# Cross attention on one core: score products of 64 rows in pairs, masks added by 32x32 blocks of the identity

## The chip, the cores and the metric

The kernel runs on one core of a Trainium2 chip. The metric is the device time of one execution in microseconds (us); of several runs the median is taken. The core has TensorE (PE in the profile: matmuls, its weight loads apart as PEld), VectorE (DVE), ScalarE (ACT), GpSimd (POOL) and SyncE (SP), which starts the DMAs. Each engine works through a queue of its own in order; the queues are tied together by semaphores.

## What is computed

A layer of cross attention with 16 heads of 8 columns and a mask, and behind it a mixture of experts. The attention, cut to its core (`L` is 512 queries in each of 4 batches, `Lk` 154 keys, `D` 128):

```python
q = (Q @ Wq.T + bq).reshape(Bq, Lq, 16, 8).transpose(0, 2, 1, 3)
k = (K @ Wk.T + bk).reshape(Bq, Lk, 16, 8).transpose(0, 2, 1, 3)
v = (V @ Wv.T + bv).reshape(Bq, Lk, 16, 8).transpose(0, 2, 1, 3)
scores = jnp.einsum('bhqd,bhkd->bhqk', q, k) / jnp.sqrt(8)
scores = jnp.where(mask == 0, -jnp.inf, scores)
out = jnp.einsum('bhqk,bhkd->bhqd', softmax(scores), v)
out = out.transpose(0, 2, 1, 3).reshape(Bq, Lq, D) @ Wo.T + bo
```

Then `x + out` is normalized, each token goes to its best 2 of 16 experts and through a shared layer, and the results are added.

## The kernel before

**Stages.** A prologue loads and normalizes (0 to some 29 us), attention follows (to some 203 us), the shared layer overlaps its end, and 48 expert tiles run from 230 to 350 us. The change touches attention and the constants that it uses.

**Attention.** `batch(b)` exists on every engine and has four steps `g`, one for each group of four heads; all is unrolled, and the order on each engine is written out by hand. A step works on group `m` = 4b + g and prepares the next groups. On TensorE:

- `keys` and `queries` project the group after the next into bank `Q_`. ScalarE (`k_hi`, `q_hi`) and VectorE (`key_stack`, `q_stack`) make stacks of them: 128 rows hold four copies of the 32 columns of four heads, of which three carry the parts of a split (a high part, a high part and a rest) that keep the product exact. Rows 96 to 127 of `qs` hold the row maxima.
- GpSimd (`key_stacks`) makes of the key stack one copy for each head, `ks`, in which the rows of the other heads are zero and one of the rows 96 to 99 is one; `ksl` holds its last columns.
- `score_rows(m, q)` (L1073): scores with 128 queries on the partitions and 2 x 154 keys along the row, two heads in bank `KS_` and two in `KS_ + 1`. For each bank a product of the whole 128x128 identity with the mask `mq_b` and a product of 96 rows. VectorE (`row_max`) reduces each bank to the negative maxima in `mpad`. Four `q` make a group. The first bank is written again when its own last reduction is done.
- `turn_max` (L1085) transposes `mpad`, and ScalarE (`q_max_rows`) puts it into rows 96 to 127 of `qs`, so that the next product subtracts the maxima by itself.
- `scores(m, t)` (L1097): scores with keys on the partitions and 512 queries along the row. t = 0 has the last 26 keys of all four heads at once, t = 1 to 4 have 128 keys of one head each; each is a mask product and a score product into bank `ST_ + n % 2`. ScalarE (`exponent`) takes the exponential into `pf`.
- `weighted(m, t)` (L1112) multiplies with the values; t = 1 to 4 write 32 partitions each of bank `O_`. `turn_out` transposes the result for VectorE's `normalize`.

The order of a step on TensorE is: scores 2, keys, rows 1, scores 3, rows 2, scores 4, rows 3, queries, `turn_max`, weighted 0, `turn_out`, scores 0 and 1 of the next group, weighted 1 to 4, rows 0 of the group after it. Some steps have more: `rank_rows` or `values` and `turn_batch` ahead of scores 3, `project` and `turn_normed` ahead of scores 4, `logits` at the end. On VectorE a step has `row_max` 1, `key_stack`, `row_max` 2, `row_max` 3, `q_stack`, `normalize`, `row_max` 0, with the steps of routing (`pick`, `slots`, `gates`) between them.

`reach(engine, semaphore, b, per, k)` waits for b * per + k.

Of the kernel before, what the change touches and what calls it, by code (L numbers as in the profile page):

```python
# [25 lines left out]
P = 128  # L26
# [4 lines left out]
NG, HG = 4, 4  # L31
NE, H = 16, 256
# [17 lines left out]
C_SELM = 130  # L50
C_SELO = 134
# [58 lines left out]
def build(nc, x, ctx_t, wq, wk, wv, wo, mask_q, mask_k, mask_kl, bias_cols, bv_rows, bo_rows, bs_rows, wg,  # L110
          b_rows, w_shared, w_up, w_down, consts, out):
    stack = ExitStack()
    with stack:
# [48 lines left out]
        mq_b, mk_b, mkl_b = sa("mq_b", [P, QT, SK], BF16), sa("mk_b", [P, S], BF16), sa("mkl_b", [32, S], BF16)  # L162
        wq_hi, wq_lo = sa("wq_hi", [P, NG * P], F32R), sa("wq_lo", [P, NG * P], F32R)
# [4 lines left out]
        vx, vl = sa("vx", [P, NH, 32]), sa("vl", [P, NG, HG, 32])  # L168

# [13 lines left out]
        ks, ksl = sa("ks", [P, NH, SKP], F32R), sa("ksl", [P, NG, HG, 32], F32R)  # L183
# [122 lines left out]
        def _(dve):  # L306
# [223 lines left out]
            def key_stack(b, m):  # L530
                reach(dve, k_part_done, b, 4, m + 1)
                reach(dve, ks_done, b, 16, 4 * m - 4)
# [251 lines left out]
        def _(pool):  # L784
            def key_stacks(b, m):

                reach(pool, k_stack_done, b, 4, m + 1)
                reach(pool, st_mm, b, 20, 5 * m + 5 - 20)
                for j in range(HG):
                    pool.tensor_scalar(ks[:, HG * (m % 4) + j, :], k_stack[:, m % 2, :],  # L790
                                       cst[:, C_SELM + j:C_SELM + j + 1],
                                       cst[:, C_SELO + j:C_SELO + j + 1], ALU.mult, ALU.add).then_inc(ks_done, 1)

                reach(pool, ks_done, b, 16, 4 * m + 4)
                pool.tensor_copy(ksl[:, m % 4, :, :],
                                 ks[:, HG * (m % 4):HG * (m % 4) + HG, P:SKP].bitcast(F32)).then_inc(ksl_done, 1)
# [70 lines left out]
        def _(act):  # L867
# [78 lines left out]
            def batch(b):  # L946
                last = b == B - 1
                for g in range(NG):
                    next1, next2 = not last or g + 1 < NG, not last or g + 2 < NG
                    exponent(b, g, 0)  # L950
                    exponent(b, g, 1)
                    if g == 0 and b >= 2:
                        gate_exp(b - 2)
                    if next2:
                        k_hi(b, g + 2)
                    if g or b:
                        outputs(b, g - 1)
                    if g == 1 and b:
                        turned_outputs(b, -1)
                    exponent(b, g, 2)  # L960
                    if g == 1 and not last:
                        context_high(b, 1)
                    exponent(b, g, 3)
                    if g == 2 and b:
# [5 lines left out]
                    exponent(b, g, 4)  # L970
# [67 lines left out]
        def _(pe):  # L1038
# [33 lines left out]

            def score_rows(b, m, q):  # L1073

                reach(pe, qs_done, b, 4, m + 1)
                reach(pe, ks_done, b, 16, 4 * m + 4)
# [20 lines left out]
            def scores(b, m, t):  # L1097

                n, g = 5 * m + t, m % 4
                reach(pe, exp_done, b, 20, n - 1)  # L1100
                o = ps[:, ST_ + n % 2, :]
                if t == 0:
                    pe.matmul(o, repb[:, :, :], mkl_b[:, :], start=True, stop=False)
                    reach(pe, qmax_done, b, 4, m + 1)
                    reach(pe, ksl_done, b, 4, m + 1)
                    lhs = ksl[:, g, :, :]
                else:
                    pe.matmul(o, identb[:, :], mk_b[:, :], start=True, stop=False)
                    lhs = ks[:, HG * g + t - 1, 0:P]
                pe.matmul(o, lhs, qs[:, g, :], start=False, stop=True).then_inc(st_mm, 1)  # L1110

            def weighted(b, m, t):  # L1112
# [9 lines left out]
                else:  # L1122
                    j = t - 1
# [63 lines left out]
            def batch(b):  # L1187
                last = b == B - 1
                for g in range(NG):
                    next1, next2 = not last or g + 1 < NG, not last or g + 2 < NG  # L1190
                    scores(b, g, 2)
# [17 lines left out]
                    scores(b, g, 4)  # L1209
# [37 lines left out]
            scores(0, 0, 0)  # L1247
            scores(0, 0, 1)
# [126 lines left out]
def constants():  # L1375
# [5 lines left out]
    c[:, C_MQ] = p // 32 == 1  # L1381
    c[:, C_MK] = p // 32 == 2
    for j in range(HG):
        c[:, C_SELM + j] = (p < 96) & ((p % 32) // DK == j)
        c[:, C_SELO + j] = p == 96 + j
# [81 lines left out]
```

## Time and profile before

| | us |
|---|---|
| median of 3 runs | 364.6 (364.32 to 366.34) |
| profiled execution | 364.53 |
| its span in the profile | 362.6 |
| TensorE busy | 294.2 (81%) |
| VectorE busy | 214.0 (59%) |
| ScalarE busy | 160.8 (44%) |
| GpSimd busy | 125.9 (35%) |
| granted TensorE clock, mean | 0.969 |

The profile is of one execution. Its matmul durations contain what a product needs to pass through and overlap with the next one's, so the cost of a matmul in a row of them is read from start to start. In a line of the timeline the square bracket gives the idle time of the engine ahead of the group and what ended it.

### The profile page before, as it was taken

To read this page: it belongs to the slowest core of one execution; us is meant where nothing else is said; L and a number is where in the kernel's file an instruction comes from. 1 tells how busy PE (TensorE), PEld (TensorE's weight loads), DVE (VectorE), ACT (ScalarE), POOL (GpSimd) and SP (SyncE) were. 2 spreads that over 40 slices of the span, in tenths; PEclk is the share of its full clock that TensorE was granted. 3 is DMA by queue.
4 is the path that set the end of the run, shared out by engine and by line. 5 is a ranking of instruction groups with operands and counts; after the bars stand their busy time and mean duration, and the time that the engine had idled before them with its cause. 6 is when DMAs were issued, how large, how long until landed. Compare 5 with 4: busy or idle time off the path is not lost.

```text
span 362.6 us, 6285 instructions
## 1 busy us (share of the span) xinstructions
PE 294.2 (81%) x1866; PEld 213.2 (59%) x1882; DVE 214.0 (59%) x714; ACT 160.8 (44%) x319; POOL 125.9 (35%) x204
## 2 busy tenths in 40 slices
PE   0147998999998999989969888588799999999910
PEld 0035555556465565645635567476698888988800
DVE  7867856654757777567942686463355535445515
ACT  1322664456754558635654462522144415334300
POOL 0333332122122235352460007162045555555540
PEclk9999999999999999999996999899999999999985
DMA  7990000000000000000010001026277787777327
GB/s 277 336 401 28 2 0 1 2 0 4 0 0 2 0 4 22 24 15 2 8 51 2 0 1 47 15 67 184 73 221 203 202 244 210 217 216 210 93 85 299
DMA packets 22176, 34.14 MB, mean 94 GB/s; under 512 B 2944, under 2 KB 11872, under 8 KB 22016
## 3 DMA queue, kind: packets, MB, share of 16 engines
q1 hardware_dynamic: 19584, 28.46, 26.0%
q0 software_dynamic: 2560, 5.28, 4.2%
q8 instruction: 16, 0.26, 0.3%
q14 instruction: 16, 0.13, 0.1%
HBM read 24.21 MB, written 9.52 MB: 93 GB/s over the span
## 4 chain that ended last, share of the span: by engine, by line
PE 62%; DVE 17%; ACT 5%; issue 5%; DMA 3%; another core or an unknown queue 3%; SPq 1%; POOL 1%; POOLq 0%; DVEq 0%; ACTq 0%
PE ps L1340 7%; PE ps L1334 6%; DVE mpad L548 6%; PE ps L1352 6%; PE ps L1110 5%; PE ps L1081 4%; PE ps L1124 4%; PE ps L1082 4%; PE ps L1041 4%; PE ps L1043 3%; PE ps L1120 3%; PE ps L1267 3%; PE ps L1042 3%; PE ps L1094 3%
## 5 line engine op out<-in xcount | busy, mean ns | idle before, releaser
L548 DVE TENSOR_REDUCE mpad<-ps 128x2 f32<-128x308 f32 x128 | 55.4, 473 | 39.0 <-PE ps L1082 34.7
L862 POOL DMA_INDIRECT result_rows<-yo,dest x48 | 45.9, 957 | 55.7 <-DVE yo L764 45.7
L790 POOL TENSOR_SCALAR ks<-k_stack,cst 128x160 fp32r<-128x160 f32 x64 | 29.8, 479 | 100.3 <-DVE k_stack L533 100.3
L927 ACT ACTIVATE pf<-ps 128x512 f32<-128x512 f32 x80 | 46.4, 597 | 20.3 <-PE ps L1124 10.6
L755 DVE SCALAR_TENSOR_TENSOR e_h<-ps,wu,e_s 128x128 f32<-128x128 f32 x96 | 29.1, 345 | 38.4 <-PE ps L1340 29.4
L1028 ACT ACTIVATE e_s<-ps,wu 128x128 f32<-128x128 f32 x96 | 29.0, 368 | 50.1 <-PE ps L1334 48.0
L828 POOL DMA_INDIRECT slot_rows<-xr,slot x32 | 31.2, 976 | 47.6 <-DVE slot L457 39.1
L1082 PE MATMUL ps<-ks,qs 96*128 96x308 f32 x128 | 46.3, 417 | 0.0
L1081 PE MATMUL ps<-mq_b,identb 128*128 128x308 bf16 x128 | 38.8, 308 | 5.2 <-DVE mpad L548 3.5
L1110 PE MATMUL ps<-qs,ks 128*128 128x512 f32 x64 | 37.4, 586 | 2.3 <-ACT pf L927 0.9
L1352 PE MATMUL ps<-wd,e_h 128*128 x192 | 32.6, 292 | 0.0
L1081 PEld LDWEIGHTS ps<-mq_b,identb 128*128 128x128 bf16 x128 | 12.5, 97 | 33.6 <-issue 26.9
L1334 PE MATMUL ps<-x_t,wu 128*128 128x128 f32 x192 | 29.5, 277 | 2.4 <-ACT x_t L1020 1.3
L1340 PE MATMUL ps<-x_t,wu 128*128 128x128 f32 x192 | 30.2, 280 | 1.5 <-DVE e_h L755 1.1
L1340 PEld LDWEIGHTS ps<-x_t,wu 128*128 128x128 f32 x192 | 25.3, 192 | 3.0 <-DVE e_h L755 2.9
L1334 PEld LDWEIGHTS ps<-x_t,wu 128*128 128x128 f32 x192 | 25.3, 192 | 2.9 <-issue 2.9
L914 ACT ACTIVATE q_part<-ps,mbq,cst 128x512 fp32r<-128x512 f32 x16 | 12.4, 777 | 31.1 <-PE ps L1043 31.1
L1082 PEld LDWEIGHTS ps<-ks,qs 96*128 96x128 f32 x128 | 26.1, 204 | 0.0
L1352 PEld LDWEIGHTS ps<-wd,e_h 128*128 128x128 f32 x192 | 25.2, 191 | 1.2
L994 ACT ACTIVATE f_s<-ps,vec 128x512 f32<-128x512 f32 x16 | 10.9, 687 | 27.4 <-PE ps L1043 18.1
L683 DVE SCALAR_TENSOR_TENSOR f_h<-ps,vec,f_s 128x512 f32<-128x512 f32 x16 | 11.9, 746 | 14.9 <-ACT f_s L994 8.0
L1041 PE MATMUL ps<-x_hi,w 128*128 128x512 f32 x32 | 14.0, 437 | 7.1 <-DVE f_h L683 7.1
(196 smaller groups left out, 580.4 us busy)
## 6 DMA issues: line engine op xcount, KB each, us to landing
wu<-w_up SPq DMA_DIRECT2D x48, 258.0 KB
slot_rows<-zero SPq DMA_DIRECT2D x1, 3120.0 KB, 18.5
xg<-slot_rows SPq DMA_DIRECT2D x12, 260.0 KB
wd<-w_down SPq DMA_DIRECT2D x1, 2048.0 KB, 11.5
xo<-result_rows SPq DMA_DIRECT2D x4, 512.0 KB, 5.4
xs<-x SPq DMA_DIRECT2D x1, 1024.0 KB, 4.8
out<-xs SPq DMA_DIRECT2D x4, 256.0 KB, 2.4
w_raw<-w_shared SPq DMA_DIRECT2D x2, 384.0 KB, 7.2
```

What stands on the lines that cost most here:

```text
L548: dve.tensor_reduce(mpad[:, m % 2, q, 96 + 2 * a:98 + 2 * a], ps[:, KS_ + a, 0:2 * SK].rearrange("p (c k) -> p c k", c=2), AX.X, ALU.max, ...
L755: dve.scalar_tensor_tensor(out=e_h[:, n % RH, cols], in0=ps[:, B_ + n % 2, cols], scalar=wu[:, n % RW, 2 * H + 2 + c:2 * H + 3 + c], in1=e ...
L790: pool.tensor_scalar(ks[:, HG * (m % 4) + j, :], k_stack[:, m % 2, :], cst[:, C_SELM + j:C_SELM + j + 1], cst[:, C_SELO + j:C_SELO + j + 1 ...
L828: pool.indirect_dma_start(out=slot_dram[:, :], out_offset=bass.IndirectOffsetOnAxis(ap=slot[:, k, t:t + 1], axis=0), in_=xr[k][:, t, :], i ...
L862: pool.indirect_dma_start(out=result_dram[:, :], out_offset=bass.IndirectOffsetOnAxis(ap=dest[:, n:n + 1], axis=0), in_=yo[:, n % 4, :], i ...
L927: act.activation(pf[:, n % RP, :], ps[:, ST_ + n % 2, :], ACT.Exp, scale=DK ** -0.5).then_inc(exp_done, 1)
L1081: pe.matmul(o, identb[:, :], mq_b[:, q:q + 1, :].to_broadcast([P, 2, SK]), start=True, stop=False)
L1082: pe.matmul(o, qs[0:96, m % 4, P * q:P * q + P], ks[0:96, h:h + 2, 0:SK], start=False, stop=True).then_inc(smax_mm, 1)
L1110: pe.matmul(o, lhs, qs[:, g, :], start=False, stop=True).then_inc(st_mm, 1)
L1334: last = pe.matmul(ps[:, A_ + n % 2, P * c:P * c + P], wu[:, n % RW, P * c:P * c + P], rows, start=True, stop=True)
L1340: last = pe.matmul(ps[:, B_ + n % 2, P * c:P * c + P], wu[:, n % RW, H + P * c:H + P * c + P], rows, start=True, stop=True)
L1352: last = pe.matmul(o, e_h[:, n % RH, P * c:P * c + P], wd[:, bass.ds(e, 1), D * c:D * c + D].rearrange("p a n -> p (a n)"), start=False, s ...
```

## The change

- A stack has two halves of 64 rows now. Rows 0 and 1 of a half are for maxima, then come 3 copies of 8 rows for each of two heads. Heads 0 and 1 of a group are in the lower half, 2 and 3 in the upper one. `ks` has two copies of a group instead of four (in copy `i`, head `i` of each half is left), and GpSimd makes two of them and `ksl` with a mask for the halves.
- `score_rows` adds the masks of both banks by eight products of 32x32 blocks of the identity, then makes two products of 64 rows, one for each bank. It waits once, for all reductions of the `q` before.
- `scores` becomes `last_scores` (t = 0, as before) and `pair_scores(m, i)`, which makes the scores of two heads in the same manner. The masks for blocks that cross between the halves are read from `mq_r` and `mk_r`, copies of the masks with their halves exchanged, made in the prologue.
- `q_max_rows` is two activations of two rows each instead of one of 32.
- The order on TensorE is: pair 0, keys, rows 1 (with `rank_rows`, `values`, `turn_batch`), rows 2, pair 1 (with `project`, `turn_normed`), rows 3, queries, `turn_max`, weighted 0, `turn_out`, last scores of the next group, weighted 1 to 4, rows 0. On ScalarE `outputs` stands ahead of exponent 1, `k_hi` behind exponent 2, `q_hi` and `q_max_rows` behind exponent 4. The heads are taken in the order 0, 2, 1, 3.

```diff
+HALF = P // 2
+ORDER = (0, 2, 1, 3)
+        mq_r, mk_r = sa("mq_r", [P, QT, SK], BF16), sa("mk_r", [P, S], BF16)
+        ksl = sa("ksl", [P, NG, HG, 32], F32R)
-        ks, ksl = sa("ks", [P, NH, SKP], F32R), sa("ksl", [P, NG, HG, 32], F32R)
+        ks = sa("ks", [P, 2 * NG, SKP], F32R)
...
                 last = dve.tensor_scalar(dst, src, 0.0, MASKED, ALU.is_equal, ALU.mult)
+            link(last)
+            for a in range(2):
+                to, of = slice(HALF * a, HALF * a + HALF), slice(HALF - HALF * a, P - HALF * a)
+                dve.tensor_copy(mq_r[to, :, :], mq_b[of, :, :])
+                last = dve.tensor_copy(mk_r[to, :], mk_b[of, :])
             last.then_inc(consts_done, 1)
...
-                    dve.tensor_reduce(mpad[:, m % 2, q, 96 + 2 * a:98 + 2 * a],
+                    dve.tensor_reduce(mpad[:, m % 2, q, HALF * a:HALF * a + 2],
...
-                for j in range(HG):
-                    pool.tensor_scalar(ks[:, HG * (m % 4) + j, :], k_stack[:, m % 2, :],
-                                       cst[:, C_SELM + j:C_SELM + j + 1],
-                                       cst[:, C_SELO + j:C_SELO + j + 1], ALU.mult, ALU.add).then_inc(ks_done, 1)
...
+                for i in range(2):
+                    pool.tensor_scalar(ks[:, u + i, :], k_stack[:, m % 2, :], cst[:, C_SELM + i:C_SELM + i + 1],
+                                       cst[:, C_SELO + i:C_SELO + i + 1], ALU.mult, ALU.add).then_inc(ks_done, 1)
...
-                act.activation(qs[96:128, m % 4, :], ps[96:128, M_, :], ACT.Copy).then_inc(qmax_done, 1)
+                for a in range(2):
+                    rows = slice(HALF * a, HALF * a + 2)
+                    last = act.activation(qs[rows, m % 4, :], ps[rows, M_, :], ACT.Copy)
+                last.then_inc(qmax_done, 1)
...
+            def add_masks(o, masks, of):
+
+                for high in (1, 0):
+                    for a in range(2):
+                        for c in (2 * high, 2 * high + 1):
+                            r = (c + 2 * a) % 4
+                            rows, cols = slice(32 * r, 32 * r + 32), slice(32 * c, 32 * c + 32)
+                            pe.matmul(o[a][cols], identb[rows, rows], of(masks[a], rows), start=True, stop=False)
+
             def score_rows(b, m, q):
...
+                reach(pe, max_done, b, 32, 8 * m + 2 * q)
+                add_masks(o, (mq_b, mq_r), lambda v, rows: v[rows, q:q + 1, :].to_broadcast([32, 2, SK]))
+                u = 2 * (m % 4)
                 for a in range(2):
-                    reach(pe, max_done, b, 32, 8 * m + 2 * q + a - 1)
-                    o = ps[:, KS_ + a, 0:2 * SK].rearrange("p (c k) -> p c k", c=2)
-                    h = HG * (m % 4) + 2 * a
-                    pe.matmul(o, identb[:, :], mq_b[:, q:q + 1, :].to_broadcast([P, 2, SK]), start=True, stop=False)
-                    pe.matmul(o, qs[0:96, m % 4, P * q:P * q + P], ks[0:96, h:h + 2, 0:SK],
+                    half = slice(HALF * a, HALF * a + HALF)
+                    pe.matmul(o[a], qs[half, m % 4, P * q:P * q + P], ks[half, u:u + 2, 0:SK],
                               start=False, stop=True).then_inc(smax_mm, 1)
...
+            def pair_scores(b, m, i):
+
+                n, g = 5 * m + 1 + 2 * i, m % 4
+                o = [ps[:, ST_ + (n + a) % 2, :] for a in range(2)]
+                reach(pe, exp_done, b, 20, n)
+                add_masks(o, (mk_b, mk_r), lambda v, rows: v[rows, :])
+                for a in range(2):
+                    half = slice(HALF * a, HALF * a + HALF)
+                    pe.matmul(o[a], ks[half, 2 * g + i, 0:P], qs[half, g, :], start=False, stop=True).then_inc(st_mm, 1)
...
-                    scores(b, g, 2)
+                    pair_scores(b, g, 0)
...
-                    scores(b, g, 3)
                     if next1:
                         score_rows(b, g + 1, 2)
+                    pair_scores(b, g, 1)
...
-                    scores(b, g, 4)
...
-                        scores(b, g + 1, 0)
-                        scores(b, g + 1, 1)
+                        last_scores(b, g + 1)
```

## Rows read from the trace of the kernel before

**Rows 1.** Page: engines, slices, granted clock, one costly group (busy, mean ns, idle)

```profile
PE 294.2 (81%) x1866; PEld 213.2 (59%) x1882; DVE 214.0 (59%) x714; ACT 160.8 (44%) x319; POOL 125.9 (35%) x204
...
PE   0147998999998999989969888588799999999910
PEclk9999999999999999999996999899999999999985
...
L790 POOL TENSOR_SCALAR ks<-k_stack,cst 128x160 fp32r<-128x160 f32 x64 | 29.8, 479 | 100.3 <-DVE k_stack L533 100.3
```

**Rows 2.** Timeline: start us, length us, operation; starts of turn_max (L1094)

```profile
43.96 0.66 PE L1094 MATMUL ps<-cst,mpad 128*128 128x128 f32 x4
...
72.64 0.66 PE L1094 MATMUL ps<-cst,mpad 128*128 128x128 f32 x4
...
81.67 0.66 PE L1094 MATMUL ps<-cst,mpad 128*128 128x128 f32 x4
...
178.04 0.66 PE L1094 MATMUL ps<-cst,mpad 128*128 128x128 f32 x4 [0.28 <-DVE mpad L548]
```

**Rows 3.** Timeline of TensorE behind turn_max, and one score product later

```profile
73.13 1.02 PE L1120 MATMUL ps<-pf,vl 128*128 128x512 f32 x2
73.99 0.60 PE L1136 MATMUL ps<-cst,o_s 128*128 128x128 f32 x4
74.52 0.39 PE L1103 MATMUL ps<-mkl_b,repb 32*128 32x512 bf16 x1
74.84 0.50 PE L1110 MATMUL ps<-qs,ksl 128*128 128x512 f32 x1
75.18 0.39 PE L1108 MATMUL ps<-mk_b,identb 128*128 128x512 bf16 x1
...
75.73 1.07 PE L1124 MATMUL ps<-pf,vx 128*32 128x512 f32 x8
76.73 0.30 PE L1081 MATMUL ps<-mq_b,identb 128*128 128x308 bf16 x1
...
77.02 0.31 PE L1081 MATMUL ps<-mq_b,identb 128*128 128x308 bf16 x1
...
88.12 0.38 PE L1108 MATMUL ps<-mk_b,identb 128*128 128x512 bf16 x1
...
88.57 0.31 PE L1081 MATMUL ps<-mq_b,identb 128*128 128x308 bf16 x1
```

**Rows 4.** Timeline of TensorE and VectorE around the last row maxima of a step

```profile
71.54 0.30 PE L1081 MATMUL ps<-mq_b,identb 128*128 128x308 bf16 x1
...
71.72 0.86 DVE L548 TENSOR_REDUCE mpad<-ps 128x2 f32<-128x308 f32 x2 [0.23 <-PE ps L1082]
```

**Rows 5.** Timeline of TensorE, first 0.015 us of the narrow weighted products

```profile
117.73 0.63 PE L1124 MATMUL ps<-pf,vx 128*32 128x512 f32 x3
```

**Rows 6.** Timeline of ScalarE: the copy of the turned maxima (L920)

```profile
37.04 0.59 ACT L920 ACTIVATE qs<-ps 32x512 fp32r<-32x512 f32 x1 [2.95 <-PE ps L1094]
```

**Rows 7.** Timeline of TensorE: its wait for an exponential

```profile
97.60 0.58 PE L1110 MATMUL ps<-qs,ks 128*128 128x512 f32 x1 [0.87 <-ACT pf L927]
```

**Rows 8.** Timeline of VectorE between two reductions of a step with picks

```profile
110.27 0.21 DVE L380 TENSOR_REDUCE m<-lg 128x4 f32<-128x64 f32 x1
...
112.17 0.86 DVE L548 TENSOR_REDUCE mpad<-ps 128x2 f32<-128x308 f32 x2
```

**Rows 9.** Timeline of ScalarE in the last step: two exponentials

```profile
199.82 1.09 ACT L927 ACTIVATE pf<-ps 128x512 f32<-128x512 f32 x2 [0.79 <-PE ps L1110]
```

**Rows 10.** Chain of waits: start us, us, what; the prologue

```profile
19.73 0.33 DVE mkl_b L519
20.08 0.45 ACT c_hi L933
```

**Rows 11.** The longest wait of TensorE, and the stretch behind it with its clock

```profile
191.20 1.11 PE L1094 MATMUL ps<-cst,mpad 128*128 128x128 f32 x4 [2.82 <-DVE mpad L548]
...
191.20:196.80 5.60, 5.60 (x14) 2.87 (x14) 1.09 (x3) 2.82 (x5) 0.00 (x0) 0.52 0.01 3
```

More of the change, by code:

```diff
@@ L50 @@
 C_SELM = 130
+C_HALF = 132
 C_SELO = 134
@@ L788, in key_stacks @@
                 reach(pool, st_mm, b, 20, 5 * m + 5 - 20)
-                for j in range(HG):
-                    pool.tensor_scalar(ks[:, HG * (m % 4) + j, :], k_stack[:, m % 2, :],
-                                       cst[:, C_SELM + j:C_SELM + j + 1],
-                                       cst[:, C_SELO + j:C_SELO + j + 1], ALU.mult, ALU.add).then_inc(ks_done, 1)
-                reach(pool, ks_done, b, 16, 4 * m + 4)
-                pool.tensor_copy(ksl[:, m % 4, :, :],
-                                 ks[:, HG * (m % 4):HG * (m % 4) + HG, P:SKP].bitcast(F32)).then_inc(ksl_done, 1)
+                u = 2 * (m % 4)
+                for i in range(2):
+                    pool.tensor_scalar(ks[:, u + i, :], k_stack[:, m % 2, :], cst[:, C_SELM + i:C_SELM + i + 1],
+                                       cst[:, C_SELO + i:C_SELO + i + 1], ALU.mult, ALU.add).then_inc(ks_done, 1)
+                reach(pool, ks_done, b, 8, 2 * m + 2)
+                full = [P, 2, 2, 32]
+                pool.tensor_tensor(ksl[:, m % 4, :, :].rearrange("p (a i) k -> p a i k", a=2),
+                                   ks[:, u:u + 2, P:SKP].bitcast(F32).unsqueeze(1).to_broadcast(full),
+                                   cst[:, C_HALF:C_HALF + 2].unsqueeze(2).unsqueeze(3).to_broadcast(full),
+                                   ALU.mult).then_inc(ksl_done, 1)
             def context_low(b):
@@ L950, in batch @@
                     exponent(b, g, 0)
-                    exponent(b, g, 1)
                     if g == 0 and b >= 2:
                         gate_exp(b - 2)
+                    if g or b:
+                        outputs(b, g - 1)
+                    exponent(b, g, 1)
+                    exponent(b, g, 2)
                     if next2:
                         k_hi(b, g + 2)
-                    if g or b:
-                        outputs(b, g - 1)
                     if g == 1 and b:
                         turned_outputs(b, -1)
-                    exponent(b, g, 2)
                     if g == 1 and not last:
@@ L963, in batch @@
                     exponent(b, g, 3)
+                    exponent(b, g, 4)
                     if g == 2 and b:
@@ L1071, in values @@
                 last.then_inc(v_mm, 1)
+            def add_masks(o, masks, of):
[5 more added lines that the diff above has]
+                            pe.matmul(o[a][cols], identb[rows, rows], of(masks[a], rows), start=True, stop=False)
             def score_rows(b, m, q):
                 reach(pe, qs_done, b, 4, m + 1)
-                reach(pe, ks_done, b, 16, 4 * m + 4)
-                for a in range(2):
-                    reach(pe, max_done, b, 32, 8 * m + 2 * q + a - 1)
-                    o = ps[:, KS_ + a, 0:2 * SK].rearrange("p (c k) -> p c k", c=2)
-                    h = HG * (m % 4) + 2 * a
-                    pe.matmul(o, identb[:, :], mq_b[:, q:q + 1, :].to_broadcast([P, 2, SK]), start=True, stop=False)
-                    pe.matmul(o, qs[0:96, m % 4, P * q:P * q + P], ks[0:96, h:h + 2, 0:SK],
+                reach(pe, ks_done, b, 8, 2 * m + 2)
+                o = [ps[:, KS_ + a, 0:2 * SK].rearrange("p (c k) -> p c k", c=2) for a in range(2)]
+                reach(pe, max_done, b, 32, 8 * m + 2 * q)
+                add_masks(o, (mq_b, mq_r), lambda v, rows: v[rows, q:q + 1, :].to_broadcast([32, 2, SK]))
+                u = 2 * (m % 4)
+                for a in range(2):
+                    half = slice(HALF * a, HALF * a + HALF)
+                    pe.matmul(o[a], qs[half, m % 4, P * q:P * q + P], ks[half, u:u + 2, 0:SK],
                               start=False, stop=True).then_inc(smax_mm, 1)
@@ L1095, in turn_max, with last_scores @@
                 last.then_inc(mt_mm, 1)
-            def scores(b, m, t):
-                n, g = 5 * m + t, m % 4
+            def last_scores(b, m):
+                n, g = 5 * m, m % 4
                 reach(pe, exp_done, b, 20, n - 1)
                 o = ps[:, ST_ + n % 2, :]
[L1102 to L1110, printed above, removed]
+                pe.matmul(o, repb[:, :, :], mkl_b[:, :], start=True, stop=False)
+                reach(pe, qmax_done, b, 4, m + 1)
+                reach(pe, ksl_done, b, 4, m + 1)
+                pe.matmul(o, ksl[:, g, :, :], qs[:, g, :], start=False, stop=True).then_inc(st_mm, 1)
+            def pair_scores(b, m, i):
[6 more added lines that the diff above has]
+                    pe.matmul(o[a], ks[half, 2 * g + i, 0:P], qs[half, g, :], start=False, stop=True).then_inc(st_mm, 1)
             def weighted(b, m, t):
@@ L1122, in weighted @@
                 else:
-                    j = t - 1
+                    j = ORDER[t - 1]
                     last = pe.matmul(ps[32 * j:32 * j + 32, O_, :], vx[:, HG * g + j, :], pf[:, n % RP, :],
@@ L1246, in _ @@
             pe.wait_ge(xlo_done, B)
-            scores(0, 0, 0)
-            scores(0, 0, 1)
+            last_scores(0, 0)
             score_rows(0, 1, 0)
@@ L1380, in constants @@
     c[:, C_ID:C_ID + P] = np.eye(P)
[L1381 to L1385, printed above, removed]
+    row = p % HALF - 2
+    data = (row >= 0) & (row < 6 * DK)
+    c[:, C_MQ] = data & (row // DK % 3 == 1)
+    c[:, C_MK] = data & (row // DK % 3 == 2)
+    for i in range(2):
+        c[:, C_SELM + i] = data & (row // (3 * DK) == i)
+        c[:, C_SELO + i] = p % HALF == i
+        c[:, C_HALF + i] = p // HALF == i
     c[:, C_EPS] = EPS
@@ L1411, in stacked @@
     def stacked(w):
-        return np.tile(np.asarray(w).T.reshape(D, NG, 1, 32), (1, 1, 4, 1)).reshape(D, NG * P)
+        w = np.asarray(w).T.reshape(D, NG, 2, 2, 1, DK)
+        rows = np.zeros((D, NG, 2, HALF), w.dtype)
+        rows[..., 2:2 + 6 * DK] = np.tile(w, (1, 1, 1, 1, 3, 1)).reshape(D, NG, 2, 6 * DK)
+        return rows.reshape(D, NG * P)
     def stacked_bias(v):
-        return np.tile(np.asarray(v).reshape(NG, 1, 32), (1, 4, 1)).reshape(NG, P).T
+        v = np.asarray(v).reshape(NG, 2, 2, 1, DK)
+        rows = np.zeros((NG, 2, HALF), v.dtype)
+        rows[..., 2:2 + 6 * DK] = np.tile(v, (1, 1, 1, 3, 1)).reshape(NG, 2, 6 * DK)
+        return rows.reshape(NG, P).T
     def halves(w):
```

3 lines of the change are left out of this document (1 added, 2 removed).

## The prediction

> **What bounds the kernel now.** The page came first [rows 1]: TensorE is busy 81% of the span and nine tenths or more of nearly every slice from 35 to 180 us, at a granted clock of nine tenths or more, which is the upper of its two levels, 2.4 GHz. This is the attention stage, the only one that the change touches; behind it come the shared layer and the experts, whose code stays as it is. The starts of `turn_max` beat time there: one step of `batch` on TensorE is the distance between two of them. From 43.96 to 178.04 lie 13 such steps, 134.1 us; a light one, without the work that only some steps have, is 72.64 to 81.67, 9.03 us [rows 2]. Last, the timeline of TensorE inside a step, start to start, since the recorded durations overlap [rows 3]. There TensorE is issue bound: `turn_max` 0.49, the first `weighted` 0.86, `turn_out` 0.53, then four short gaps. The reader should see that VectorE's row maxima are nearly hidden: two reductions take 0.86 [rows 4], TensorE writes the first bank again while the second one is being reduced, and a score product stands between any two `score_rows`. The same holds for ScalarE, which waits for TensorE between exponentials. So at present any gain of TensorE is a gain, as long as it doesn't bring the maxima out of hiding.
>
> **Terms.** A 308-column mask with its product takes 0.29 (76.73 to 77.02), so 0.145 a stream; 512 columns take 0.45 a pair (88.12 to 88.57), so 0.225. Going from the 32-row mask `mkl_b` to a full product costs 0.32 instead of 0.225: 0.10 for the change of form. Into the 128x32 products of `weighted` it is 75.18 to 75.73, 0.55 against 0.45: 0.10. Out of them, 1.00 against the 0.86 of two full passes: 0.14, with their stagger. I take 0.10 for every change between full, 64-row and 32x32 forms; between the two narrow forms no row exists, so the bounds are 0 and 0.14. After a change the weights are not loaded ahead: the product on `ksl` takes 0.33, 0.11 more than its stream. All from [rows 3]. Of the four column tiles of `weighted` three start within 0.015 us [rows 5] and eight passes take 1.00 together, so narrow tiles do run side by side here. For eight mask products I take 0.05 of stagger, and 0.03 for loading 32 columns (a quarter of the 0.11).
>
> **Part 1, `score_rows`.** Removed: four streams, 0.58. Added: change of form 0.10, load 0.03, masks 0.145 with stagger 0.05, change 0.10, load 0.11 (both halves at once), both products together 0.145. That is 0.68, or 0.58 where TensorE has waited before and the first change is hidden. Bounds: 0.29, if neither change, loads nor stagger show (two streams), and 0.83, if the masks need two rounds.
>
> **Part 2, `pair_scores`.** Removed: 0.90 for two heads. Added by the same list with 0.225: 0.84; bounds 0.45 and 1.07. Leaving a narrow form costs `keys` and `queries` 0.10 each. So the halved products pay for the changes of form and little more.
>
> **Part 3, the waits, which is where the time goes.** Before, the first half of `score_rows(q)` needed only the first reduction of q-1. Now all masks stand ahead of both products, and the wait is for `8 * m + 2 * q`: both reductions. Besides, `scores(3)` stood between rows 1 and rows 2, and now nothing does in a light step. From a start of `score_rows` to the next one's earliest start it is its length, 0.18 until VectorE starts (the first product's stream had ended at 71.54, where the next mask's starts; VectorE started at 71.72), 0.86 of reductions and 0.06 back (end 72.58, `turn_max` 72.64) [rows 2, 4]: 1.10 beyond the length. Everything behind that wait on TensorE's queue stands too: `pair_scores(1)`, hence exponentials 3 and 4, `queries` and `turn_max`.
>
> A light step from `turn_max` = 0: 0.49 + 0.86 + 0.53 + 0.32 + 0.34 + 0.10 + 1.00 = 3.64 [rows 3] (the second score product ahead of `weighted` is gone, its change of form stays). Rows 0 end at 4.22, pair 0 at 5.06, `keys` (three loads of 0.11, and 0.10) near 5.46. Rows 1 run to 6.14; rows 2 can't start before 7.24, a wait of 1.10, and end at 7.82; pair 1 ends at 8.66, but rows 3 wait until 8.92 and end at 9.50; `queries` are covered; `turn_max` at 10.60. Against 9.03: 1.6 more. `k_hi` now follows exponentials 1 and 2, and `key_stack` is ready near 7.5, before reduction 2 at 8.0: nothing. `q_max_rows` becomes two activations of 512 columns, 0.59 each [rows 6] whatever their partitions; they end near 12.4 and the product on `ksl` comes at 12.8: nothing in a step, 0.5 at the start. GpSimd makes two copies of 160 columns fewer; it waits for VectorE 100 us in all [rows 1], so nothing. `outputs` moves ahead into an idle place of ScalarE.
>
> **The sum.** Thirteen steps of 10.60 are 137.8. Missing `turn_out` in the first: -0.53. `turn_batch`, `values` (6 loads, 0.66) and `rank_rows` fall into the wait of 1.10 at no cost. `project` (8 x 0.11 = 0.88) lies behind pair 1 and moves rows 3 by 0.83, three times: 2.5. Twice the ScalarE wait of 0.87 stays [rows 7] and `turn_normed` adds 0.38: 2.5. Twice `logits` (12 x 0.11 = 1.30) and VectorE's picks, 110.27 to 112.17, 1.90 of work between reductions 1 and 2 where 0.82 is free [rows 8]: 2 x 2.4 = 4.8. Together 147.1, which is 13.0 over 134.1. The step after them at their mean, 1.0. The last step has two rounds of pair 0.84, 0.18, two exponentials 1.09 [rows 9], 4.3 in all, where 0.45, 0.18, three exponentials left of five and a hand-over made about 2.6: 1.7. The prologue: four copies (64 partitions by 512 or 616 elements) and a wait behind `mkl_b`, which the chain shows directly ahead of ScalarE's `c_hi` [rows 10]. The nearest row is that cast, 0.33 for 512; the bounds are 0.15 and 0.45 each, and with 0.3 it is 1.2. Four rounds of rows with less cover: 1.0 (0 to 2); the second activation 0.5; step 0, three rounds of 1.68 and a start of 1.3 where 4.4 were (from the first exponential to 43.96): 2.0. The prologue is 4.7. The sum is 13.0 + 1.0 + 1.7 + 4.7 = 20.4. The profiled execution took 364.5 (span 362.6 and 1.9 around it), as good as the median of 364.6. So 385.
>
> **Rivals.**
> *Cheap changes.* If changing between the narrow forms costs nothing and leaving them neither, a light step is 9.96, 0.64 less: 16 x 0.64 = 10 off, 375. The two full-form rows speak against it, though a narrow tile may empty faster than a full one.
> *Masks in two rounds.* Each strip of 32 rows serves two masks. If these take turns, rows grow by 0.145 four times and pair 0 by 0.225, 0.8 a step, 13 in all: 398. The four column tiles of `weighted`, which share all rows, speak against it [rows 5].
> *Masks one by one.* Four masks in four different row strips write one bank. If they can't do so at once, rows grow by 3 x 0.145 and a pair by 3 x 0.225: 2.4 a step, 38 in all, 423. No row of before has two row strips on one bank, so 0.08 stays for it. The Trainium skill has such a rule, "TensorEngine Tiling (Array Packing)", section "Restrictions and Gotchas": different row tiles cannot access the same bank at the same time. By that rule it is this case. The Trainium skill's page "TensorE: Matmul & The Clock Gate", section "Part 3: Packing small matmuls", gives 16 tiles of 32x32 a speedup of 10.6, but with one bank for each row of tiles; no run here shows either.
> *Faster.* TensorE hides changes, loads and stagger behind its streams: `score_rows` 0.29, pair 0.45. Then the light step is 9.1, no dearer than before, and the steps with extra work gain, since that work fills the waits: `project` steps 0.9 to 1.1 each, `logits` steps 0.8. Over 13 steps this is -7.8, the prologue and the last steps give back 3.4: 360. It decides from a `score_rows` below some 0.36. For it speaks that full-form loads are hidden now; against it every change of form in [rows 3].
> *The clock.* After the wait of 2.8 us before 191.20 the granted clock was 0.52, 1.2 GHz, for the next 5.6 us [rows 11]. A wait of 0.9 before 97.60 did not lower it. If the new waits of 1.1 did so in half of the steps, some 7 us of streams would double in 8 of them: 440.
>
> **Chances.** Forecast 385: 0.48. Cheap changes 0.17, two rounds 0.14, one by one 0.08, faster 0.08, clock 0.05. The range 368 to 402 holds the first three and takes in the bounds of the copies and the prologue. A measurement here tells about 0.5%, 1.8 us: faster 0.08, within 0.03, slower 0.89.
>
> **What would show it.** `turn_max` to `turn_max` near 10.6 in a light step; before rows 2 an idle TensorE of about 1.0 released by `mpad`, in most steps; from a mask's start to the second product's end of stream 0.6 to 0.7; ScalarE and VectorE no busier but for the copies. I'd be wrong if rows 2 start right behind rows 1, if the masks' starts are far apart (rounds), or if the granted clock leaves 1.00 between 50 and 180 us.

## The result

The changed kernel takes 411.97 us (median of 10 runs, 410.95 to 413.71); the kernel before took 368.52 in 10 runs (364.32 to 370.89). The ratio is 1.123, 95% interval 1.119 to 1.128; it leaves out three runs of before that were over 1.5% above its fastest. The change is slower by 12%, where 385 us with a range of 368 to 402 was forecast. The direction was right, the size was not.

| | before | after |
|---|---|---|
| profiled execution, us | 364.53 | 413.93 |
| span | 362.6 | 412.1 |
| TensorE busy | 294.2 | 330.8 |
| VectorE busy | 214.0 | 215.8 |
| ScalarE busy | 160.8 | 169.9 |
| GpSimd busy | 125.9 | 112.5 |
| mean granted clock | 0.969 | 0.876 |

The page of after, engines and slices; these lines answer to [rows 1]:

```profile
PE 330.8 (80%) x2458; PEld 220.1 (53%) x2458; DVE 215.8 (52%) x718; ACT 169.9 (41%) x335; POOL 112.5 (27%) x172
...
PE   0167889898979999889999498868879998999930
...
PEclk9999997687895787958769769998999999999985
```

The third line is the news: between 60 and 250 us the granted clock falls again and again, where before it fell once. The beat of a step, as in [rows 2], from the timeline of TensorE (start, length, operation); the second number doubles as a clock, 0.66 at the upper level and 1.05 at the lower one:

```profile
51.64 1.06 PE L1121 MATMUL ps<-cst,mpad 128*128 128x128 f32 x4
...
90.58 1.05 PE L1121 MATMUL ps<-cst,mpad 128*128 128x128 f32 x4
...
102.68 1.06 PE L1121 MATMUL ps<-cst,mpad 128*128 128x128 f32 x4
...
115.13 0.66 PE L1121 MATMUL ps<-cst,mpad 128*128 128x128 f32 x4
...
224.31 0.66 PE L1121 MATMUL ps<-cst,mpad 128*128 128x128 f32 x4
```

The thirteen steps from 51.64 to 224.31 last 172.7 us where 134.1 were: 38.6 of the 49.5 us. Another 7.7 us stand ahead of them (51.64 against 43.96), 3.9 in the step after them (17.05 against 13.16). Behind the last `turn_max` it is nearly as before (170.7 us against 171.4). One step of TensorE, from its timeline, as in [rows 3]:

```profile
94.88 0.41 PE L1109 MATMUL ps<-ks,qs 64*128 64x308 f32 x2
95.23 0.39 PE L1097 MATMUL ps<-mk_b,identb 32*32 32x512 bf16 x2
95.23 0.39 PE L1097 MATMUL ps<-mk_r,identb 32*32 32x512 bf16 x2
...
95.56 0.50 PE L1142 MATMUL ps<-qs,ks 64*128 64x512 f32 x2
96.00 0.34 PE L1058 MATMUL ps<-c_hi,wk_hi 128*128 128x160 f32 x1
...
96.49 0.30 PE L1097 MATMUL ps<-mq_b,identb 32*32 32x308 bf16 x2
...
96.74 0.41 PE L1109 MATMUL ps<-ks,qs 64*128 64x308 f32 x2
98.20 0.30 PE L1097 MATMUL ps<-mq_b,identb 32*32 32x308 bf16 x2 [1.04 <-DVE mpad L559]
...
98.46 0.63 PE L1109 MATMUL ps<-ks,qs 64*128 64x308 f32 x2
99.02 0.61 PE L1097 MATMUL ps<-mk_b,identb 32*32 32x512 bf16 x2
```

All eight masks start within 0.02 us (not all of their lines are shown), a `score_rows` takes 0.25 to its products, and the wait of 1.04 for the maxima stands ahead of rows 2, released by `mpad`, as forecast. From rows 1 to rows 2 it is 1.71 us (1.78 in the forecast). Then, at 98.5, the same product lasts 0.63 instead of 0.41 and the next masks 0.61 instead of 0.39: the clock has fallen. The stretches of this step, with the granted clock as third number from the end:

```profile
98.25:105.25 7.00, 7.00 (x40) 3.65 (x41) 2.58 (x6) 3.04 (x5) 1.68 (x5) 0.51 0.01 4
105.25:114.00 8.75, 8.29 (x90) 4.39 (x88) 3.43 (x9) 4.67 (x9) 2.43 (x6) 1.00 0.00 0
```

Between 45 and 250 us the clock is at its lower level, 1.2 GHz, in eleven such stretches of 3.5 to 14 us, 86 us in all; before, once in this stage, for 7 us.

### The profile page after: what moved, and what is told of

The parts are those of the page before. It is cut to its first block, busy times and chain, and to the rows that moved or that the text cites. A ratio compares the mean times of both kernels' runs of the same rounds, so it can differ in the third digit from the quotient of the medians.

```text
span 412.1 us, 7441 instructions
## 1 busy us (share of the span) xinstructions
PE 330.8 (80%) x2458; PEld 220.1 (53%) x2458; DVE 215.8 (52%) x718; ACT 169.9 (41%) x335; POOL 112.5 (27%) x172
## 4 chain that ended last, share of the span: by engine, by line
PE 68%; DVE 13%; issue 5%; ACT 5%; another core or an unknown queue 3%; DMA 2%; SPq 1%; POOL 1%; POOLq 0%; DVEq 0%; ACTq 0%
PE ps L1097 7%; PE ps L1369 7%; PE ps L1109 6%; PE ps L1058 6%; DVE mpad L559 5%; PE ps L1152 5%; PE ps L1363 5%; PE ps L1381 5%; PE ps L1060 4%; PE ps L1059 4%; PE ps L1156 3%; PE ps L1121 3%; PE ps L1142 3%; PE ps L1296 3%
## 5 line engine op out<-in xcount | busy, mean ns | idle before, releaser
L944 ACT ACTIVATE pf<-ps 128x512 f32<-128x512 f32 x80 | 44.3, 595 | 72.9 <-PE ps L1142 52.5
L802 POOL TENSOR_SCALAR ks<-k_stack,cst 128x160 fp32r<-128x160 f32 x32 | 15.1, 480 | 155.1 <-DVE k_stack L544 155.1
L1097 PE MATMUL ps<-mq_b,identb 32*32 32x308 bf16 x256 | 23.5, 348 | 18.1 <-DVE mpad L559 17.3
L1109 PE MATMUL ps<-ks,qs 64*128 64x308 f32 x128 | 32.1, 498 | 0.0
L1097 PEld LDWEIGHTS ps<-mq_b,identb 32*32 32x32 bf16 x256 | 7.5, 91 | 40.8 <-issue 37.9
L1152 PE MATMUL ps<-pf,vl 128*128 128x512 f32 x32 | 25.1, 879 | 0.0
L1097 PE MATMUL ps<-mq_r,identb 32*32 32x308 bf16 x256 | 23.5, 350 | 0.0
L936 ACT ACTIVATE qs<-ps 2x512 fp32r<-2x512 f32 x32 | 18.8, 587 | 8.8 <-PE ps L1121 7.8
L1109 PEld LDWEIGHTS ps<-ks,qs 64*128 64x128 f32 x128 | 14.6, 224 | 12.1 <-issue 6.6
```

What stands on the lines that cost most here:

```text
L944: act.activation(pf[:, n % RP, :], ps[:, ST_ + n % 2, :], ACT.Exp, scale=DK ** -0.5).then_inc(exp_done, 1)
L1097: pe.matmul(o[a][cols], identb[rows, rows], of(masks[a], rows), start=True, stop=False)
L1109: pe.matmul(o[a], qs[half, m % 4, P * q:P * q + P], ks[half, u:u + 2, 0:SK], start=False, stop=True).then_inc(smax_mm, 1)
L1152: last = pe.matmul(ps[:, O_, :], vl[:, g, :, :], pf[:, n % RP, :], start=True, stop=False, skip_group_check=True)
```

## The experiments

Two questions: what do the waits and the narrow products cost by themselves, and which of them lowers the clock? All ratios are to the kernel before on the same chip. The expectations speak of three theories: idle (the waits alone lower the clock), narrow (the narrow products alone do) and, put up after the first runs and ahead of experiment 2 and of the last ones, joint (only both together do).

**1. The wait alone.** Everything wide, but with the waits and the order of the changed kernel.

```diff
                 for a in range(2):
-                    reach(pe, max_done, b, 32, 8 * m + 2 * q + a - 1)
...
+                reach(pe, max_done, b, 32, 8 * m + 2 * q)
...
-                    scores(b, g, 3)
                     if next1:
                         score_rows(b, g + 1, 2)
+                    scores(b, g, 3)
+                    scores(b, g, 4)
```

> The kernel before, with nothing narrow: full masks and full products, but score_rows waits for both reductions of the q before, nothing stands between rows 1 and rows 2, and TensorE and ScalarE follow the order of the changed kernel. Idle theory (the new wait of about 1 us ahead of rows 2 lowers TensorE's clock): the mean granted clock falls to about 0.88, the time is near 400 us. Narrow theory (products of 32x32 and of 64 rows count for little with the clock gate): the clock stays at 0.96 or more, and only the waits of 0.7 to 0.8 us a step are paid: 376 to 382 us.

Measured: 366.5 us, ratio 1.0005 (0.996 to 1.005), clock 0.971. A light step took 9.81 us instead of 9.03, as the forecast's way of adding says (a wait of 0.76 ahead of rows 2), but the thirteen steps only 137.8 instead of 134.1: in the steps with much routing work VectorE had been late before as well, and there the wait costs nothing new. Both theories' numbers were too high; the idle one is wrong by its clock.

**2. A longer wait, still wide.** The same with one useless reduction more.

```diff
+                if q == 1:
+                    reach(dve, smax_mm, b, 32, 8 * m + 2 * q + 1)
+                    dve.tensor_reduce(idle_out[:, :], ps[:, KS_, 0:2 * SK].rearrange("p (c k) -> p c k", c=2), AX.X, ALU.max)
```

> The kernel of e1_wait_alone (all products wide) with one more, useless, reduction on VectorE ahead of those of q = 1, so that TensorE waits some 1.25 us before rows 2 instead of 0.8: longer than the 1.04 us of the changed kernel. Idle theory with a threshold between 0.8 and 1.04 us of waiting: the clock falls, mean below 0.92, 385 us or more. Joint theory (the clock falls where TensorE's waits and narrow products come together): the clock stays above 0.96, and only the added 0.47 us in most steps is paid: 370 to 376 us.

Measured: 374.7 us, ratio 1.021 (1.012 to 1.031), mean clock 0.964. The first line is from the timeline of its TensorE, the second is the stage from 45 to 196 us in the view of windows:

```profile
84.16 0.29 PE L1085 MATMUL ps<-mq_b,identb 128*128 128x308 bf16 x1 [1.14 <-DVE mpad L552]
```

```profile
45.00:196.00 151.00, 135.02 (x771) 79.86 (x784) 100.83 (x314) 84.54 (x147) 49.58 (x114) 1.00 0.02 6
```

TensorE waited 1.14 us in this light step, longer than the 1.04 of the changed kernel, and up to 1.69 in others (before 63.55), and between 45 and 196 us the clock never left its upper level. Time and clock are what the joint theory expected. So among the products of the kernel before, waits of this length did not lower it.

**3. Narrow masks alone.** The order and the waits of before; the masks of the four 128-key scores by the blocks of the diagonal.

```diff
-                    pe.matmul(o, identb[:, :], mk_b[:, :], start=True, stop=False)
+                    for c in range(4):
+                        rows = slice(32 * c, 32 * c + 32)
+                        pe.matmul(o[rows], identb[rows, rows], mk_b[rows, :], start=True, stop=False)
```

> The kernel before with one thing narrow: the masks of the scores with 128 keys are added by the four 32x32 blocks of the diagonal, each product after them has all 128 rows, and order and waits are those of before. Changes of form cost about 0.35 us in each of four score products of a step: 1.4 us a step, some 22 in all. Idle theory: no wait is added, the clock stays at 0.96 or more, 386 to 394 us. Narrow theory: the clock falls below 0.93 and the time goes above 400 us. If four row strips cannot write one bank at once, the four mask blocks last 0.9 us instead of 0.25 and the time is above 420.

Measured: 375.1 us, ratio 1.025 (1.014 to 1.035), clock 0.965. The timeline of its TensorE:

```profile
80.61 0.39 PE L1110 MATMUL ps<-mk_b,identb 32*32 32x512 bf16 x4
80.93 0.50 PE L1112 MATMUL ps<-qs,ks 128*128 128x512 f32 x1
81.26 0.24 PE L1041 MATMUL ps<-c_hi,wk_hi 128*128 128x160 f32 x1
```

Four blocks in four row strips, all writing one bank, take 0.32 to the product behind them: a stream of 0.225 and the 0.10 of a change of form. They don't wait for the bank, so the rival with masks one by one falls. The one with two rounds is not tested here, since each strip has one mask; it falls by the trace of the changed kernel, where eight blocks, two in each strip, take 0.33 (95.23 to 95.56). The rule of the Trainium skill ("TensorEngine Tiling (Array Packing)", section "Restrictions and Gotchas") that different row tiles cannot access one bank at the same time does not hold for these blocks, which write different partitions of it. A mask with its product costs 0.65 instead of 0.45. I had expected 0.35 more each, and 386 to 394 us. The clock did not fall between 45 and 200 us.

**4. Wide masks in the changed kernel.** Its waits, order and 64-row products stay.

```diff
-                add_masks(o, (mq_b, mq_r), lambda v, rows: v[rows, q:q + 1, :].to_broadcast([32, 2, SK]))
+                for a in range(2):
+                    pe.matmul(o[a], identb[:, :], mq_b[:, q:q + 1, :].to_broadcast([P, 2, SK]), start=True, stop=False)
...
-                add_masks(o, (mk_b, mk_r), lambda v, rows: v[rows, :])
+                for a in range(2):
+                    pe.matmul(o[a], identb[:, :], mk_b[:, :], start=True, stop=False)
```

> The changed kernel, with the eight 32x32 mask products replaced by the two full 128x128 ones; 64-row products, order and waits as in the changed kernel. By the changed kernel's trace the full masks cost 0.15 us more per score_rows and 0.2 more per pair. Narrow theory (the mask blocks lower the clock): the clock comes back to 0.96, 392 to 398 us, faster than the changed kernel in spite of the longer streams. Idle theory: the waits are as long as before, the clock stays below 0.9, 420 to 432 us.

Measured: 401.2 us, ratio 1.092 (1.081 to 1.103), clock 0.938. Masks that take longer make the kernel faster than the changed one (1.123). TensorE's clock fell in four stretches of the stage (from 62.0, 75.75, 123.5 and 226.0, some 7 us each) instead of eleven; a light step at the upper level took 11.05, half a microsecond more than with blocks (10.52, experiment 5). So blocks are cheaper in themselves, and what they lose is lost with the clock. The time lies between the two expectations, nearer to the narrow one.

**5. Fillers.** The changed kernel with useless products into the free bank `T_` ahead of rows 2, in 12 of 15 steps; once full ones, once of four blocks of 32x32 side by side.

```diff
+                        if g != 1 or b == 0:
+                            reach(pe, on_done, b, 4, g - 1)
+                            for _ in range(3 if g == 3 else 5):
+                                pe.matmul(ps[:, T_, :], identb[:, :], mk_b[:, :], start=True, stop=True)
                         score_rows(b, g + 1, 2)
```

> The changed kernel, with three to five useless full 128x128 products of 512 columns (about 0.7 to 1.1 us) into a free bank ahead of rows 2, in 12 of the 15 steps; they fill the wait. Both theories let the clock rise, since TensorE is both less idle and wider: above 0.95 and 383 to 390 us, although TensorE has more to do. If the clock was not the cost of the change, it is 412 us or more.

> As with the full filler, but each useless product is made of four 32x32 blocks of the diagonal side by side: TensorE is as busy in time in the former wait, with a quarter of the cells. Idle theory: the same as with the full filler, clock above 0.95, 383 to 390 us. Narrow theory: the clock stays near 0.88, 410 to 416 us.

Measured: 396.3 us with full ones, ratio 1.079 (1.069 to 1.088), and 395.9 with narrow ones, ratio 1.076 (1.064 to 1.089), clock 0.931. The changed kernel gets 16 us faster by doing more, though not down to the 383 to 390 expected. The light step with narrow fillers, from the timeline of its TensorE:

```profile
89.74 0.30 PE L1097 MATMUL ps<-mq_b,identb 32*32 32x308 bf16 x2
...
90.33 1.26 PE L1240 MATMUL ps<-mk_b,identb 32*32 32x512 bf16 x20
91.45 0.30 PE L1097 MATMUL ps<-mq_b,identb 32*32 32x308 bf16 x2
```

Rows 1 to rows 2 is 1.71 again, so the fillers hide in the wait, and the step from 84.26 to 94.78 took 10.52 us: 10.60 was forecast, 12.10 is what the changed kernel took, with the same waits and the clock falling. With narrow fillers there is no wide product more than in the changed kernel, and in this step the clock stays up. But it still fell three times in the run, from 124.75, 176.0 and 213.5 us. A wait of 1.16 (before 212.43) stands ahead of the third; ahead of the first two there is none. The view of windows around the first one:

```profile
117.00:124.75 7.75, 7.69 (x60) 4.41 (x58) 3.85 (x9) 4.93 (x9) 0.00 (x0) 1.00 0.01 2
124.75:135.25 10.50, 10.50 (x70) 5.80 (x69) 5.70 (x18) 3.98 (x8) 1.68 (x5) 0.51 0.00 0
```

TensorE was busy 7.69 of the 7.75 us before, and the clock fell all the same. The first two falls are in steps with `logits`, whose twelve products of 16 columns start 0.11 apart. At the same place the changed kernel has two of its eleven stretches, from 139.25 and 193.75 us; ahead of the first TensorE was busy 6.73 of 6.75 us. In the kernel before and in experiments 1 to 3 the steps with `logits` kept the upper level. So with narrow products the clock did fall without a wait, in these steps; in the light step it fell behind the wait of 1.04 and stayed up where the wait was filled.

**6. Fillers everywhere.** Full ones, also ahead of pair 0 in every fourth step and in the first, and in the prologue.

```diff
+                    if g == 3 or (b == 0 and g == 0):
+                        reach(pe, on_done, b, 4, g - 1)
+                        fill(5)
                     pair_scores(b, g, 0)
```

> The changed kernel with useless full products in all of its longer gaps of TensorE: five ahead of rows 2 in 12 steps, five ahead of pair 0 in every fourth step (where it waits for an exponential) and in the first step, and eight in the prologue. If everything beyond the forecast of 385 us is the clock, the first step and the steps that still fell with the fillers before rows 2 alone recover too: mean clock above 0.95, 382 to 390 us, although TensorE does some 18 us of useless work. If the pairs cost more than the terms of the forecast, the clock recovers and the time stays at 394 us or more.

Measured: 395.9 us, ratio 1.083 (1.073 to 1.093), clock 0.956: the second outcome. But here the fillers ahead of pair 0 were not free. Fourth steps took 14.12 us, and the step of `values` in the first batch 12.50 where it was 10.86 with the narrow fillers of experiment 5, so they cost 1.6 us there. The clock fell once in the thirteen steps (from 113.0 us, behind a wait of 1.17), in a step of 13.57 that took 11.99 at the upper level in experiment 5. The thirteen steps took 154.2; less 1.64 in each of the three with fillers ahead of pair 0, and less 1.58 for that fall, they come to 147.7 us at the upper level, an estimate. The forecast had 147.1.

**7. The waits covered by work that has to be done.** The changed kernel, reordered.

```diff
+                    pair_scores(b, g, 1)
                     if next1:
                         score_rows(b, g + 1, 2)
-                    pair_scores(b, g, 1)
...
+                    if next2:
+                        queries(b, g + 2)
                     if next1:
                         score_rows(b, g + 1, 3)
-                    if next2:
-                        queries(b, g + 2)
+                    if g or b:
+                        turn_out(b, g - 1)
```

> The changed kernel, reordered on TensorE alone: pair 1 between rows 1 and rows 2, queries between rows 2 and rows 3, turn_out ahead of turn_max, so that the waits for the maxima are covered by work that has to be done. Idle theory: clock above 0.95, a light step near 9.8 us, 378 to 386 us. Narrow theory: the clock stays near 0.88, 398 to 405 us, since only the waits themselves are saved.

Measured: 404.3 us, ratio 1.104 (1.094 to 1.114), mean clock 0.926. Light steps at the upper level took 10.25, less than with any filler. New is a wait, in the steps where `turn_out` now stands ahead of `turn_max`. The waits of TensorE between 45 and 210 us:

```profile
PE ps L1168 <- DVE xs L586: 5.4, 3, 2.1
PE ps L1121 <- DVE mpad L559: 3.6, 8, 1.0
PE ps L1168 <- DVE x_lo L373: 3.3, 2, 1.6
```

`turn_out` (L1168) waits for `add_attention` and `batch_low`, up to 2.1 us, and behind three of these five waits (before 107.60, 121.17 and 158.26) the clock fell. This run does not tell the theories apart: it removed one wait and made another. The time lies in the range of the narrow theory (398 to 405 us), but the clock is not its 0.88.

**8. Without the masks of `score_rows`.** A softmax doesn't change with what is subtracted, so the maxima may be taken over all keys; the masks of the scores themselves stay. Once in the kernel before, once in the changed one.

```diff
-                    pe.matmul(o, identb[:, :], mq_b[:, q:q + 1, :].to_broadcast([P, 2, SK]), start=True, stop=False)
                     pe.matmul(o, qs[0:96, m % 4, P * q:P * q + P], ks[0:96, h:h + 2, 0:SK],
-                              start=False, stop=True).then_inc(smax_mm, 1)
+                              start=True, stop=True).then_inc(smax_mm, 1)
```

> The kernel before without the masks of score_rows: the maxima are then taken over all 154 keys instead of the allowed ones. A softmax is the same whatever is subtracted from a row, and the masks stay in scores(), so the output is that of the reference as long as no masked score is far above all others. 8 mask products of 0.145 us a step go, 1.16 us, and a step stays bound by TensorE's issue: 12 to 18 us off, 350 to 356 us. If the row maxima on VectorE are the bound instead: within 4 us of before.

> The changed kernel without the masks of score_rows (again the maxima are over all keys, nothing else changes). Each score_rows loses the eight blocks and a change of form: 0.60 becomes about 0.36 at the full clock, 1.0 us a step, 15 us in all, 396 us if the clock stays at 0.88. Joint theory: TensorE does still less, so the clock falls in more stretches, mean below 0.87, and part of the gain is lost: 398 to 406 us.

Measured: from before, 359.9 us, ratio 0.984 (0.974 to 0.993), faster than both kernels. From the changed one, 389.6, ratio 1.062 (1.053 to 1.071), clock 0.891. The first gained some 6 us where 12 to 18 were expected. A light step went from 9.03 to 8.68, not by 1.16, and the timeline of its TensorE says why. The first two lines are of the step before the light one, the last three of the light one:

```profile
71.64 0.70 PE L1081 MATMUL ps<-ks,qs 96*128 96x308 f32 x2 [0.21 <-DVE mpad L548]
...
73.03 0.70 PE L1081 MATMUL ps<-ks,qs 96*128 96x308 f32 x2 [0.23 <-DVE mpad L548]
...
78.45 0.55 PE L1081 MATMUL ps<-ks,qs 96*128 96x308 f32 x2
...
80.61 0.70 PE L1081 MATMUL ps<-ks,qs 96*128 96x308 f32 x2
81.32 0.39 PE L1107 MATMUL ps<-mk_b,identb 128*128 128x512 bf16 x1
```

TensorE now waits for the reductions, ahead of rows 2 and rows 3 and between their two products: rows 2 of the light step take 0.71 (80.61 to 81.32), where rows 0 take 0.40 (78.45 to the masks at 78.85). Even the kernel before stood only 0.35 us from this bound in a light step.

This run also has a fall of the clock with no narrow product more than before. The third line is from the view of windows:

```profile
155.10 0.70 PE L1081 MATMUL ps<-ks,qs 96*128 96x308 f32 x2 [1.35 <-DVE mpad L548]
...
156.94 0.91 PE L1093 MATMUL ps<-cst,mpad 128*128 128x128 f32 x4 [0.44 <-DVE mpad L548]
...
157.00:160.75 3.75, 3.75 (x11) 1.97 (x11) 1.89 (x8) 1.51 (x3) 1.78 (x2) 0.54 0.11 36
```

It is a step with `logits` again, with waits of 1.35 and 0.44 us behind their products. The like step before it had waits of 1.35 (before 112.95) and 0.43, and kept the upper level. So the joint theory, that only both together lower the clock, fails in both directions (here and in experiment 5). What stands is a matter of degree: waits, narrow products and, as it seems, the short products of `logits` all work against the upper level. That `logits` counts was not tried by itself, nor were the 64-row products. The second run did better than either theory: 22 us off where 6 to 16 were expected. Its clock is no lower than that of the changed kernel although TensorE has less to stream: eleven stretches again, but 68 us in them instead of 86. Why is left open.

## Why the prediction was wrong

*What bounds the kernel, and the terms.* Right. TensorE's issue bounds the stage, the stage alone changed. A change of form cost 0.10, eight masks ran side by side, and the loads of 64-row weights were exposed by 0.11. Stagger (0.05) and the load of the blocks (0.03) did not show, so `score_rows` took 0.60 instead of 0.68 and a pair 0.77 (95.23 to 96.00) instead of 0.84. Against the 0.58 and 0.90 of before the change gains 0.13 in a pair and nothing in `score_rows`.

*The waits.* Right in place and length, 1.04 for the forecast's 1.10. But "the waits, which is where the time goes" is only half true: with wide products the same order, with a wait of 0.76 in a light step, cost 3.7 us of profile in thirteen steps and nothing that the medians can tell (experiment 1). The rest of the 13.0 that I had put on them would be the changes of form, which lengthen the same chain from rows to rows; no run shows this part by itself.

*The sum.* 13.0 for the thirteen steps is 147.1 us, and 147.7 is the estimate from the filled runs for the upper clock level. That they agree so well is in part luck: the light step is right (10.52 against 10.60), the steps with `logits` come to some 12.5 where 13.0 was forecast, and others are up to 0.4 longer than forecast (11.00 for 10.60). In the changed kernel these steps took 172.7, so by this estimate 25 of the 29 us that the forecast lacks are the clock in them; the prologue with step 0 adds 3 (7.7 against 4.7). There TensorE stayed at the lower level until about 52 us by the lengths of its products, after 33 before; with fillers (experiment 6) it rose by 42.15, and step 0 ended 1.3 us earlier. The last steps differ by 0.5 in sum, by luck: 3.9 and -0.7 where 1.0 and 1.7 stood.

*The copies.* They took 1.05 us on the chain (1.2 in the sum), and yet cost nothing, which hides 1.2 of what the prologue took beyond its other terms: `keys` start at 22.64 in both kernels. These are VectorE and GpSimd of after, from the timeline:

```profile
19.91 0.32 DVE L529 COPY mq_r<-mq_b 64x616 bf16<-64x616 bf16 x1
...
20.68 0.28 DVE L530 COPY mk_r<-mk_b 64x512 bf16<-64x512 bf16 x1
...
21.61 0.89 POOL L815 TENSOR_TENSOR c_lo<-ctx_s,c_hi 128x288 fp32r<-128x288 f32 x1 [3.13 <-ACT c_hi L950]
22.64 0.47 PE L1058 MATMUL ps<-c_hi,wk_hi 128*128 128x160 f32 x1 [7.80 <-POOL c_lo L815]
```

GpSimd's `c_lo` took 0.89 us here and 1.80 in the kernel before, where it started at 20.70. What halved it was not tried.

*The step that failed* is the rival of the clock, at 0.05. I argued from waits alone: 0.9 us before 97.60 had not lowered the clock [rows 7], 2.8 before 191.20 had [rows 11], so 1.1 would not. For waits among the products of before this held, up to 1.69 in experiment 2. But a single wait was poor ground either way: in experiment 1 a longer one ahead of the last `turn_max` than that of [rows 11] was followed by no fall. The second line is from the view of windows:

```profile
197.04 0.66 PE L1094 MATMUL ps<-cst,mpad 128*128 128x128 f32 x4 [2.92 <-DVE mpad L548]
...
197.00:204.00 7.00, 6.73 (x39) 3.77 (x40) 2.70 (x10) 4.02 (x7) 0.00 (x0) 1.00 0.01 2
```

What the argument left out is that the change also makes the products around the waits narrow, while nearly every product of the trace of before was wide or, in `weighted`, four tiles wide. I had no row of narrow products with a wait behind them, so the chance should have been far larger. The sign that the forecast named for itself, a granted clock that leaves 1.00 between 50 and 180 us, came true. The price of that rival was too high (440): I let a step with a fall cost 7 us, while the ten stretches of the thirteen steps, some 7 us each, cost 2.5 each (25 in all).

*The rivals with masks in rounds:* one by one (0.08) fell with experiment 3, two rounds (0.14) with the 0.33 for eight masks of the changed kernel, and *cheap changes* and *faster* with the 0.10 between each pair of forms.

## What to carry to other kernels

Splitting a product into narrow tiles costs a change of form on each side and an exposed weight load; here 0.3 us, as much as the streams of 308 columns that it saved (0.29), and two thirds of those of 512 (0.45). Where it also takes away a double buffer, read the new chain from start to start, and ask what it leaves between the waits: narrow products with waits, and in steps with many short products even without, were followed by a lower clock, and that was the dearer half. A useless product in such a wait tells in one run whether the clock is the cost. And ask first if the work is needed at all: leaving out the masks of the maxima gained 6 us, while packing them gained nothing (0.60 against 0.58).

## What was not expected of the hardware

Waits of 0.7 to 1.69 us among the products of before left TensorE's clock up for a whole stage (experiment 2); the changed kernel's waits of 0.7 to 1.5 among narrow products went with eleven stretches at the lower level. No single wait decided it: the clock fell with TensorE busy 7.69 of 7.75 us, in a step with many short products between narrow ones (experiment 5), and kept up behind a wait of 2.92 (experiment 1). With useless work in the waits the kernel was 16 us faster. The granted clock isn't always in the record: at 41.65 us after's masks of 308 columns took 0.44 and its clock row says 1.00, where 0.30 is their length at the upper level; the lengths of equal products are the safer reading. Four 32x32 tiles in four row strips wrote one bank at the same time, in 0.32 us to the next product.
